# A graph layer on one core: attention's last pass written out by itself, with the output weight prepared inside it

## The chip, the cores and the metric

The kernel runs on one core of a Trainium2 chip. The metric is the device time of one execution in microseconds (us). Three executions before the change took 1634.94, 1631.38 and 1641.88 us; the median is 1634.94 us.

## What is computed

Cut to what matters, the layer is a normalisation, the sum of a graph convolution and a random-feature attention, and a quantised feed-forward block:

```python
xn = _layernorm(x)                                        # 1250 nodes x 1024
x  = x + gnn(xn, edge_weight, W, b, src, dst) + mix(xn)   # attention below
x  = x + ffn(_layernorm(x), w_gate, w_up, w_down)

# mix: 16 heads of 64, m = 256 random features
Q, K, V = heads(x @ wq.T), heads(x @ wk.T), heads(x @ wv.T)
phi(u)  = concat([cos(u @ rf.T), sin(u @ rf.T)]) * exp(-|u|^2 / 2) / sqrt(m)
KV      = einsum('bhnd,bhnv->bhdv', phi(K), V)
out     = einsum('bhnd,bhdv->bhnv', phi(Q), KV) / max(phi(Q) . sum_n phi(K), 1e-6)
return out @ wo.T
```

## The kernel before, in words

Four functions run one behind the other, each as a block with a barrier of all engines at its end: `node_stage` (normalisation and edge sums), `attention_stage`, `output_stage` (the product with `wo`, the addition to x, histograms of the edges for the norms) and `feed_forward_stage`. The change lies in the second and third, and in where some tensors of the fourth stand.

Wherever float32 precision is wanted, an operand is split: ScalarE (ACT) copies the raw values to a rounded type (the "high" part, `w_high`, `high`), VectorE (DVE) subtracts to get the rest (the "low" part, `w_low`, `low`), and TensorE (PE) does three products, high x high, high x low, low x high.

**`attention_stage`** holds all of x, high and low, in `xa` (128 partitions, 2 x 8 x 1250 values). Eight passes of a hardware loop (`Fori(0, JP)`, JP = 8) handle two heads each. The 1250 nodes go in ten tiles of 125, in chunks of 500, 500 and 250 (`CH`). The order on every engine is written by hand in two tables. `K_PLAN` goes with the first half of a pass (features of K, and their product with V into `acc`), and it projects Q of the same pass in its gaps. `Q_PLAN` goes with the second half, in seven steps: steps 0 to 5 begin with `angles(c, m)` (the products of Q with the random features, chunk c, into the PSUM banks `fea`), and the entries behind it are

- `("p", m, c, first, end)`: matmuls of the projection m (0 is Q, 1 is K, 2 is V) of chunk c. In `Q_PLAN` they are K and V of the next pass;
- `("n", m)`: squared norms of m by matmuls with two columns (`hsel`), then the exponential on ACT;
- `("out", c, h)`: the product of Q's features with KV for chunk c and head h (`output` on PE, `scaled` on DVE);
- `("o", c)`: transposes of the result on PE, copied by ACT into `ot`;
- `("v", c)`: transposes and scaling of V; `("k",)`: the first angles of the next pass;
- `("w", m)`: splitting of a weight for a later pass.

Between angles and output lies a chain over two engines for each of 12 units (chunk, feature half m, head): `rounded` (ACT), `remainder` (DVE, two instructions), `q_sincos` (ACT, two activations, sine and cosine, into `qf`). `output` of a chunk needs all four of its units. `qf` has room for one chunk, so `q_sincos` of chunk c and head h waits until `output(c-1, h)` has read it. `rounded` and `remainder` have two buffers, `fea` and `gen` three PSUM banks each.

SyncE's queue (SP) loads the raw weights of later passes into `w_raw` (three slots) and stores `ot` to `o_scr` at the end of each pass. Since the last pass is an iteration like the others, it projects K and V of a pass that doesn't come (the index of the weight wraps round, `% JP`), and loads and splits three more weights.

**`output_stage`** loads the eight rows of blocks of `wo` into four slots, splits each on ACT and DVE into its own `wt`, computes eight small steps on the edge table (`tile_f`, `row_f`, `wpart`), and only then splits the first tile of attention's result (`of`, loaded behind `wo`); ten tiles of 2 x 24 matmuls follow.

Each float32 matmul stands in the trace as two records (the 16 matmuls of one `output` as 32), a matmul on split operands as one.

## Time and profile before

| | |
|---|---|
| median of three runs | 1634.94 us (1631.38 to 1641.88) |
| the profiled execution | 1639.13 us, span in the trace 1637.4 us |
| TensorE busy | 1417.8 us, 87% of the span |
| VectorE, ScalarE, GpSimd busy | 61%, 45%, 9% |
| granted TensorE clock, mean | 0.923 of full |

The span is what the trace covers; the execution's own time is 1.7 us longer. A busy share says that an engine had instructions in flight, not that it did useful work or set the time: what counts in a stretch is which engine the others wait for. In a timeline row of matmuls, the busy times of neighbours overlap by some tenths of a microsecond; lengths of chains are taken from start to start.

### The profile page before, as it was taken

The page shows a single profiled execution, that of the slowest core. Times are in us where ns is not written, and L with a number is a line of the kernel's source. Part 1 is how long each engine was busy: PE and PEld are TensorE (multiplying, and loading weights), DVE is VectorE, ACT ScalarE, POOL GpSimd, SP SyncE. Part 2 cuts the span into 40 slices and gives each one's busy share as a digit, 9 for nine tenths or more (in the row PEclk, how much of TensorE's full clock was granted, in tenths as well). Part 3 has the DMA queues.
Part 4 walks back from the last instruction along what each step waited for, and adds up shares of the span by engine and source line. Part 5 has one row for each costly group of instructions (what it writes and reads, how often), then busy time and mean ns, then how long its engine had stood idle before and what let it go on. Part 6 is the DMA issues. An engine that isn't in the chain of part 4 may idle for free. (4 is left out here: it accounts for less than half of the span.)

```text
span 1637.4 us, 29537 instructions
## 1 busy us (share of the span) xinstructions
PE 1417.8 (87%) x9854; PEld 1127.8 (69%) x9855; DVE 995.4 (61%) x1967; ACT 733.8 (45%) x1130; POOL 146.5 (9%) x254
## 2 busy tenths in 40 slices
PE   2998989759999999999999999999929995789993
PEld 1776767646786878778687786877818884566662
DVE  6777777646547384573936638375466666655553
ACT  3232232244556565564655546655420015544443
POOL 4343434400000000000000000000010000000000
PEclk9899999969999999999999999999959997989997
DMA  4212121250000010100101000010064446222121
GB/s 149 75 64 95 63 98 57 76 206 26 1 27 28 13 41 0 46 8 13 41 0 54 0 26 29 10 44 0 26 213 153 153 153 225 98 80 71 59 77 51
DMA packets 51170, 108.38 MB, mean 66 GB/s; under 512 B 16610, under 2 KB 31202, under 8 KB 50756
## 3 DMA queue, kind: packets, MB, share of 16 engines
q1 hardware_dynamic: 51140, 108.01, 19.5%
q8 instruction: 16, 0.26, 0.1%
q14 instruction: 14, 0.11, 0.0%
HBM read 75.75 MB, written 32.25 MB: 66 GB/s over the span
## 5 line engine op out<-in xcount | busy, mean ns | idle before, releaser
L1050 PE MATMUL a_psg<-a_x,a_wt 128*128 128x500 f32 (+1 forms) x1872 | 426.4, 377 | 16.0 <-DVE a_x L911 10.4
L1050 PEld LDWEIGHTS a_psg<-a_x,a_wt 128*128 128x128 f32 x1872 | 329.1, 201 | 88.0 <-issue 28.6
L803 ACT ACTIVATE a_qf<-a_r 125x512 f32<-125x512 f32 (+2 forms) x176 | 102.9, 585 | 170.4 <-PE a_psa L1145 105.5
L379 DVE TENSOR_SCALAR n_ohs<-n_iotas,n_edget 125x1256 bf16<-125x1256 int16 x236 | 130.0, 551 | 45.6 <-issue 29.2
L1145 PEld LDWEIGHTS a_psa<-a_kv,a_qf 128*125 128x125 f32 x1280 | 145.3, 189 | 6.6 <-issue 4.7
L1145 PE MATMUL a_psa<-a_kv,a_qf 128*125 128x65 f32 x1280 | 145.6, 271 | 3.4 <-ACT a_qf L804 3.4
L923 DVE SCALAR_TENSOR_TENSOR a_r<-a_u,a_psf 125x512 f32<-125x512 f32 (+2 forms) x178 | 111.8, 628 | 43.2 <-ACT a_u L795 41.6
L795 ACT ACTIVATE a_u<-a_psf,a_cround 125x512 f32<-125x512 f32 (+2 forms) x178 | 108.8, 645 | 64.8 <-PE a_psf L1090 40.1
L466 PE MATMUL n_psa<-n_ohd,n_ohs 125*128 125x75 bf16 x2320 | 106.4, 206 | 24.4 <-DVE n_ohd L382 19.2
L1401 PE MATMUL o_pso<-o_wt,o_oh 128*125 128x512 f32 x480 | 116.2, 402 | 3.9 <-DVE o_oh L1330 3.9
L804 ACT ACTIVATE a_qf<-a_u,a_cquarter 125x512 f32<-125x512 f32 (+2 forms) x176 | 117.2, 666 | 0.0
L286 ACT ACTIVATE n_sums<-n_psa 125x375 f32<-125x375 f32 x100 | 43.0, 482 | 165.3 <-PE n_psa L472 162.2
L466 PEld LDWEIGHTS n_psa<-n_ohd,n_ohs 125*128 125x128 bf16 x2320 | 93.3, 103 | 32.4 <-DVE n_ohd L382 31.0
L1401 PEld LDWEIGHTS o_pso<-o_wt,o_oh 128*125 128x125 f32 x480 | 90.0, 189 | 26.0 <-issue 3.9
L447 PE MATMUL n_psy<-n_whi,n_xt 128*125 128x512 f32 x320 | 87.7, 412 | 14.1 <-DVE n_xt L401 14.1
L963 DVE TENSOR_TENSOR a_kl<-a_qf,a_kh 125x1024 fp32r<-125x1024 f32 x80 | 98.1, 1226 | 2.8
L850 DVE TENSOR_TENSOR a_wt<-a_wraw,a_wt 128x1024 fp32r<-128x1024 f32 x29 | 35.4, 1223 | 95.6 <-ACT a_wt L747 95.5
L382 DVE SCALAR_TENSOR_TENSOR n_ohd<-n_nodes,n_edget,n_wpart 125x75 bf16<-125x75 f32 x236 | 84.7, 359 | 10.5 <-POOL n_nodes L233 10.5
L447 PEld LDWEIGHTS n_psy<-n_whi,n_xt 128*125 128x125 f32 x320 | 58.8, 191 | 28.2 <-DVE n_xt L401 15.0
L1270 POOL MEMSET o_zero<- 1x125 bf16 x1 | 0.2, 195 | 868.2 <-POOLq L511 868.2
L926 DVE TENSOR_SCALAR a_u<-a_r 125x512 int32<-125x512 int32 (+2 forms) x178 | 71.3, 400 | 6.1
L1110 PE MATMUL a_psa<-a_kh,a_vh 125*65 125x512 f32 x160 | 66.1, 413 | 9.9 <-DVE a_kl L963 9.9
(266 smaller groups left out, 2149.3 us busy)
## 6 DMA issues: line engine op xcount, KB each, us to landing
f_araw<-at_scr SPq DMA_DIRECT2D x12, 625.0 KB, 8.9
at_scr<-n_at SPq DMA_DIRECT2D x50, 125.0 KB, 1.9
n_xin<-in_x_dram SPq DMA_DIRECT2D x12, 512.0 KB, 4.3
o_x<-in_x_dram SPq DMA_DIRECT2D x12, 512.0 KB, 4.1
f_xin<-x_scr SPq DMA_DIRECT2D x12, 512.0 KB, 4.2
o_of<-o_scr SPq DMA_DIRECT2D x12, 500.0 KB, 6.1
a_wraw<-in_wk_dram SPq DMA_DIRECT2D x11, 512.0 KB, 3.2
a_wraw<-in_wv_dram SPq DMA_DIRECT2D x11, 512.0 KB, 3.9
```

Source lines behind the costliest of these rows:

```text
L379: nc.vector.tensor_scalar(oh_s[par][:, h, :], iota_s[:, :], edge_t[:, 0, bass.ds(c, 1)], None, ALU.is_equal)
L382: nc.vector.scalar_tensor_tensor(out=oh_d[par][:, h, :].rearrange("p (m d) -> p m d", m=PARTS), in0=nodes[par][:, :, :], scalar=edge_t[:, ...
L447: ins = nc.tensor.matmul(ps_y[b][:, :], xt[s][:, part, k, :], w[:, k, b * 512:(b + 1) * 512], start=(m == 0 and k == 0), stop=(m == 2 and ...
L466: ins = nc.tensor.matmul(ps_a[par][j // 5][:, (j % 5) * PARTS * WIN:(j % 5 + 1) * PARTS * WIN], oh_s[par][:, h, j * TR:j * TR + P], oh_d[p ...
L795: nc.scalar.activation(ub[n % 2][0:rows, 0:size], fea[UNIT[n] % 3][0:rows, 0:size], ACT.Identity, bias=c_round[0:rows, 0:1]).then_inc(s_u, 1)
L803: nc.scalar.activation(sin_out, rb[n % 2][0:rows, 0:size], ACT.Sin, scale=-TWO_PI)
L804: nc.scalar.activation(cos_out, ub[n % 2][0:rows, 0:size], ACT.Sin, bias=c_quarter[0:rows, 0:1], scale=-TWO_PI).then_inc(s_sc, 1)
L923: nc.vector.scalar_tensor_tensor(out=r, in0=u, scalar=ROUND, in1=fea[UNIT[n] % 3][0:rows, 0:size], op0=ALU.subtract, op1=ALU.subtract).the ...
L963: nc.vector.tensor_tensor(kl[k][:, :, :], kf[k], kh[k][:, :, :].bitcast(F32), ALU.subtract).then_inc(s_kl, 1)
L1050: ins = nc.tensor.matmul(bank[:, 0:size], wt[:, m, pw, k, :], xa[:, px, k, o:o + size], start=(n == 0), stop=(n == MM - 1))
L1145: ins = nc.tensor.matmul(acc[h][0:TR, i * DV:(i + 1) * DV], qf[:, h, f, i * TR:(i + 1) * TR], kv[:, h, f, :], start=(f == 0), stop=(f == N ...
L1401: ins = nc.tensor.matmul(ps_o[2 * s + b], oh[s][:, po, k, :], wt[:, pw, k, b * 512:(b + 1) * 512], start=(a == 0 and k == 0), stop=(a == 2 ...
```

## The change

1. The loop runs seven passes (`Fori(0, LAST)`), and the eighth is written behind it with its own table `LAST_Q`, in place of `Q_PLAN`. This table has no projections of K and V, no norms of K, no V transposes, no angles for a next pass and no `w` entries.
2. ACT has an order of its own in the last second half: `q_sincos` is put closer behind `rounded`, unit by unit, in place of by twos.
3. Entries `("wo", k)` load and split block k of `wo`: SP loads it into slot k % 3 of `w_raw` (k = 0 to 2 when the last weight loads have landed, k = 3 to 7 when block k - 3 has been split), ACT and DVE write it over `xa`, which nobody reads any more once Q is projected. Three of the weight loads of the last pass are gone, and with them their splitting.
4. `output_stage` neither loads nor splits `wo`. Its first transfer is the first tile of attention's result, whose low part DVE computes ahead of the eight steps on the edge table.
5. The tensor `wide` (the former `xa`) lives until the end, and some tensors of `feed_forward_stage` are placed in it.

```diff
+        LAST_Q = [[("n", 0)],
+                  [("wo", 0)],
+                  [("out", 0, 0), ("wo", 1)],
+                  [("out", 0, 1), ("wo", 2)],
+                  [("o", 0), ("out", 1, 0), ("wo", 3)],
+                  [("out", 1, 1), ("wo", 4), ("wo", 5)],
+                  [("o", 1), ("out", 2, 0), ("out", 2, 1), ("wo", 6), ("wo", 7), ("o", 2)]]
...
 # attention, SP
+            def store(j):
+                sp.wait_ge(s_ot, j * 3 + 6)
+                sp.dma_start(o_scr[bass.ds(j, 1), :, :].rearrange("a p n -> p (a n)"), ot[:, :]).then_inc(s_st, 16)
+
+            with sp.Fori(0, LAST) as j:
                 for m in (1, 0, 2):
...
+                store(j)
+            for k in range(KD):
+                if k < 3:
+                    sp.wait_ge(s_raw[k], 16 * (JP + AHEAD[k]))
+                else:
+                    sp.wait_ge(s_wolo, k - 2)
+                sp.dma_start(w_raw[:, k % 3, :], wo[k]).then_inc(s_wo[k % 3], 16)
+            store(LAST)
...
 # attention, ACT and DVE: the new entry
+                if kind == "wo":
+                    k = piece[1]
+                    act.wait_ge(s_wo[k % 3], 16 * (k // 3 + 1))
+                    act.wait_ge(s_gen, j * NG + NS + use(j, ("p", 0, 2, 0, MM)) + 1)
+                    nc.scalar.activation(wo_t[:, 0, k, :], w_raw[:, k % 3, :], ACT.Copy).then_inc(s_wohi, 1)
...
+                if kind == "wo":
+                    k = piece[1]
+                    dve.wait_ge(s_wohi, k + 1)
+                    nc.vector.tensor_tensor(wo_t[:, 1, k, :], w_raw[:, k % 3, :], wo_t[:, 0, k, :].bitcast(F32),
+                                            ALU.subtract).then_inc(s_wolo, 1)
...
 # attention, ACT, second half
+                if last:
+                    act.wait_ge(s_kl, j * NT + NT)
+                    for i in range(7):
+                        c = i // 2
+                        if i < 6:
+                            size = chunk(c)[1]
+                            rounded(j, NT + 2 * i, P, size)
+                            if i % 2 == 0 or c == 0:
+                                rounded(j, NT + 2 * i + 1, P, size)
+                                q_sincos(2 * i)
+                            if i < 2:
+                                q_sincos(2 * i + 1)
+                            elif i % 2 == 1:
+
+                                q_sincos(2 * i - 1)
+                                rounded(j, NT + 2 * i + 1, P, size)
+                                q_sincos(2 * i)
+                                q_sincos(2 * i + 1)
+                        for piece in LAST_Q[i]:
+                            if piece[0] != "out":
+                                read(j, piece)
...
 # every engine
+            with pe.Fori(0, LAST) as j:
+                one_pass(j)
+            one_pass(LAST)
...
 # output_stage, SP
-            for k in range(KD):
-                if k >= 4:
-                    sp.wait_ge(s_wlo, k - 3)
-                sp.dma_start(w_raw[k % 4][:, :], wo[k]).then_inc(s_w[k % 4], 16)
-                if k == KD - 1:
+            for s in range(2):
+                sp.dma_start(of[s][:, :, :], o_scr[:, :, s * TR:(s + 1) * TR].rearrange("j p n -> p j n")
+                             ).then_inc(s_o[s], 16)
+                if s == 0:
                     sp.dma_start(edge_p[:, :, :], edges).then_inc(s_e, 16)
...
+                sp.dma_start(xin_p[s][:, :], x[s]).then_inc(s_x[s], 16)
...
 # output_stage, ACT, DVE and PE
-            for k in range(KD):
-                act.wait_ge(s_w[k % 4], (k // 4 + 1) * 16)
-                nc.scalar.activation(wt[:, 0, k, :], w_raw[k % 4][:, :], ACT.Copy).then_inc(s_whi, 1)
...
-            for k in range(KD):
-                dve.wait_ge(s_whi, k + 1)
-                nc.vector.tensor_tensor(wt[:, 1, k, :], w_raw[k % 4][:, :], wt[:, 0, k, :].bitcast(F32),
-                                        ALU.subtract).then_inc(s_wlo, 1)
+            low(0, 0)
             dve.wait_ge(s_e, 16)
...
-            low(0, 0)
...
-            pe.wait_ge(s_wlo, KD)
```

Three places show how the instructions now stand in a row. First PE in the last second half, around the outputs of chunk 1 (`L1050` are projections, `L1145` outputs, `L1129` angles, `L1066` transposes of the result). Before:

```order
L1032 MATMUL a_psf<-a_hsel,a_sq 125x2 x10
L1050 MATMUL a_psg<-a_x,a_wt 128x500 x24
L1064 REGISTER_ALU
L1066 MATMUL a_psg<-a_ident,a_o 128x125 x4
L1013 REGISTER_ALU x2
L1129 MATMUL a_psf<-a_qt,a_bd 128x250 x6
L1050 MATMUL a_psg<-a_x,a_wt 128x500 x8
L1141 REGISTER_ALU
L1142 REGISTER_ALU
L1145 MATMUL a_psa<-a_kv,a_qf 125x65 x16
L1050 MATMUL a_psg<-a_x,a_wt 128x500 x8
L1145 MATMUL a_psa<-a_kv,a_qf 125x65 x16
```

PE now, from the norms of Q on (`L1208` angles, `L1224` outputs, `L1143` transposes of the result):

```order
L1109 MATMUL a_psf<-a_hsel,a_sq 125x2 x10
L1244 MATMUL a_psa<-a_ident,a_vt 128x65 x8
L1208 MATMUL a_psf<-a_qt,a_bd 128x500 x12
L1224 MATMUL a_psa<-a_kv,a_qf 125x65 x16
L1208 MATMUL a_psf<-a_qt,a_bd 128x500 x6
L1224 MATMUL a_psa<-a_kv,a_qf 125x65 x16
L1208 MATMUL a_psf<-a_qt,a_bd 128x250 x6
L1143 MATMUL a_psg<-a_ident,a_o 128x125 x4
L1224 MATMUL a_psa<-a_kv,a_qf 125x65 x16
L1208 MATMUL a_psf<-a_qt,a_bd 128x250 x6
```

What stood between angles and outputs is gone; the order of those two is kept.

Second SP, from the last instructions of attention's loop to the first transfers of the output stage. Before:

```order
L711 DMA o_scr<-a_ot 128x1250
L703 REGISTER_ALU
L703 COMPARE_AND_BRANCH
L511 UNCONDITIONAL_BRANCH
L1234 UNCONDITIONAL_BRANCH
L1239 DMA o_wraw<-in_wo_dram 128x1024 x8
L1241 DMA o_edge<-in_edges_dram 128x480
L1243 DMA o_of<-o_scr 128x8x125
```

SP now:

```order
L730 COMPARE_AND_BRANCH
L743 DMA a_wraw<-in_wo_dram 128x1024 x8
L728 DMA o_scr<-a_ot 128x1250
L511 UNCONDITIONAL_BRANCH
L1313 UNCONDITIONAL_BRANCH
L1316 DMA o_of<-o_scr 128x8x125
L1319 DMA o_edge<-in_edges_dram 128x480
```

The eight loads of `wo` have moved ahead of the last store, across the barrier, and the first load of attention's result is the stage's first transfer.

Third ACT at the end of the last pass (`L788` writes the high part of a block of `wo`, shown under the name `a_x` of the place; `L831` is `rounded`, `L842` and `L843` are sine and cosine, `L813` copies the result):

```order
L831 ACTIVATE a_u<-a_psf,a_cround 128x250
L842 ACTIVATE a_qf<-a_r 128x250
L843 ACTIVATE a_qf<-a_u,a_cquarter 128x250
L842 ACTIVATE a_qf<-a_r 128x250
L843 ACTIVATE a_qf<-a_u,a_cquarter 128x250
L788 ACTIVATE a_x<-a_wraw 128x1024 x2
L813 ACTIVATE a_ot<-a_psg 128x500
L788 ACTIVATE a_x<-a_wraw 128x1024 x2
L813 ACTIVATE a_ot<-a_psg 128x250
```

Blocks 4 to 7 of `wo` stand around the copies of chunks 1 and 2; the last copy comes behind block 7.

## Rows read from the trace of the kernel before

**Rows 1.** Stretches of the end of attention and of the gap behind: busy time by engine, clock.

```profile
core 0: us, PE busy (x) PEld busy (x) DVE busy (x) ACT busy (x) POOL busy (x), PEclk, DMA share, GB/s
1120.48:1186.96 66.48, 63.86 (x421) 55.26 (x420) 28.13 (x75) 34.25 (x61) 0.00 (x0) 0.92 0.05 16
1186.96:1220.02 33.06, 0.34 (x3) 0.29 (x3) 18.68 (x23) 11.45 (x11) 7.54 (x8) 0.51 0.70 232
```

**Rows 2.** The first stretch, records of L1050 (projections) alone: PE, PEld, clock, DMA share, GB/s.

```profile
1120.48:1186.96 66.48, 33.80 (x145) 26.09 (x144) 0.92 0.05 16
```

**Rows 3.** Timeline of PE, last second half: start, duration, form, idle ahead.

```profile
1120.48 0.95 PE L1129 MATMUL a_psf<-a_qt,a_bd 64*128 64x500 f32 x6
...
1127.28 1.62 PE L1129 MATMUL a_psf<-a_qt,a_bd 64*128 64x500 f32 x6
...
1138.81 3.61 PE L1145 MATMUL a_psa<-a_kv,a_qf 128*125 128x65 f32 x32
...
1186.11 0.43 PE L1066 MATMUL a_psg<-a_ident,a_o 125*128 125x125 f32 x2 [1.65 <-DVE a_o L948]
```

**Rows 4.** Timeline of ACT, last pass: the chain of Q's features, and its last copy.

```profile
1128.93 1.25 ACT L795 ACTIVATE a_u<-a_psf,a_cround 128x500 f32<-128x500 f32 x2 [0.93 <-PE a_psf L1129]
...
1142.45 0.62 ACT L803 ACTIVATE a_qf<-a_r 128x500 f32<-128x500 f32 x1 [3.77 <-PE a_psa L1145]
1142.98 0.70 ACT L804 ACTIVATE a_qf<-a_u,a_cquarter 128x500 f32<-128x500 f32 x1
...
1186.58 0.38 ACT L777 ACTIVATE a_ot<-a_psg 128x250 f32<-128x250 f32 x1 [1.23 <-PE a_psg L1066]
```

**Rows 5.** Timeline of DVE, last pass and start of the output stage.

```profile
1138.21 0.67 DVE L923 SCALAR_TENSOR_TENSOR a_r<-a_u,a_psf 128x500 f32<-128x500 f32 x1 [2.53 <-ACT a_u L795]
1138.92 0.42 DVE L926 TENSOR_SCALAR a_u<-a_r 128x500 int32<-128x500 int32 x1
...
1189.50 1.22 DVE L850 TENSOR_TENSOR a_wt<-a_wraw,a_wt 128x1024 fp32r<-128x1024 f32 x1
...
1215.59 0.32 DVE L1317 TENSOR_SCALAR o_tile<-o_edge 125x320 f32<-125x320 f32 x1
...
1218.69 1.20 DVE L1330 TENSOR_TENSOR o_oh<-o_of,o_oh 128x1000 fp32r<-128x1000 f32 x1
...
1225.97 1.55 DVE L1349 TENSOR_TENSOR o_rhs<-o_oht,o_wpart 125x640 bf16<-125x640 bf16 x2
```

**Rows 6.** Landing times: the tile of attention's result, and a block of weights.

```profile
DMA to landing us min/median/max: 4.2/6.1/9.0
DMA to landing us min/median/max: 3.0/3.3/7.5
```

**Rows 7.** PE in two stretches of the last pass: busy, granted clock, DMA.

```profile
1127.00:1133.00 6.00, 6.00 (x20) 0.50 0.00 0
1133.00:1153.00 20.00, 20.00 (x146) 1.00 0.00 0
```

**Rows 8.** PE and ACT at the start of the output stage, from the timeline.

```profile
1215.82 1.04 ACT L1292 ACTIVATE o_oh<-o_of 128x1000 fp32r<-128x1000 f32 x1 [1.40 <-DMA o_of<-o_scr]
...
1220.02 13.82 PE L1401 MATMUL o_pso<-o_wt,o_oh 128*125 128x512 f32 x48 [3.86 <-DVE o_oh L1330]
...
1235.52 11.37 PE L1401 MATMUL o_pso<-o_wt,o_oh 128*125 128x512 f32 x48
```

**Rows 9.** PE in code outside a loop, attention's start.

```profile
345.38 16.81 PE L1050 MATMUL a_psg<-a_x,a_wt 128*128 128x500 f32 x72 [10.42 <-DVE a_x L911]
```

**Rows 10.** SP's queue at the change of stage.

```profile
1191.37 0.36 SPq L711 DMA_DIRECT2D o_scr<-a_ot  x1
1196.69 11.30 SPq L1239 DMA_DIRECT2D o_wraw<-in_wo_dram  x8
...
1208.51 0.43 SPq L1243 DMA_DIRECT2D o_of<-o_scr  x1
```

**Rows 11.** A transfer four times as long, from the page's DMA issues.

```profile
f_raw<-in_w_up_dram SPq DMA_DIRECT2D x1, 2048.0 KB, 15.8
```

More of the change, by code:

```diff
@@ L591, in attention_stage @@
         s_st = sem("a_stored")
+        s_wo = [sem(f"a_out_weight_loaded{m}") for m in range(3)]
+        s_wohi = sem("a_out_weight_high")
+        s_wolo = sem("a_out_weight_low")
         MM = 3 * KD
@@ L799, in _, with one_pass @@
                 rounded(0, n, TR, 512)
-            with act.Fori(0, JP) as j:
+            def one_pass(j):
+                last = is_last(j)
                 def sincos(n, rows, size, sin_out, cos_out):
@@ L825, in q_sincos @@
                     sincos(NT + n, P, size, qf[:, h, 2 + m, 0:size], qf[:, h, m, 0:size])
[L827 to L844 removed]
+                if last:
[18 more added lines that the diff above has]
+                                read(j, piece)
+                else:
+                    for i in range(7):
+                        if i < 6:
+                            for n in (2 * i, 2 * i + 1):
+                                rounded(j, NT + n, P, chunk(i // 2)[1])
+                            if i == 0:
+                                act.wait_ge(s_kl, j * NT + NT)
+                            if i not in (2, 4):
+                                q_sincos(2 * i)
+                                q_sincos(2 * i + 1)
+                        for piece in Q_PLAN[i]:
+                            if piece[0] == "out":
+                                if i < 6:
+                                    q_sincos(2 * i + piece[2])
+                            elif piece[0] == "k":
+                                for n in range(2):
+                                    rounded(j + 1, n, TR, 512)
+                            else:
+                                read(j, piece)
@@ L931, in _, with one_pass @@
                 remainder(0, n, TR, 512)
-            with dve.Fori(0, JP) as j:
+            def one_pass(j):
+                last = is_last(j)
                 def scaled(c, h):
@@ L980, in _ @@
                         ins.then_inc(s_kve, 1)
-                    for piece in Q_PLAN[i]:
+                    for piece in (LAST_Q if last else Q_PLAN)[i]:
                         if piece[0] == "out":
@@ L990, in _ @@
                                 remainder(j + 1, n, TR, 512)
+            with dve.Fori(0, LAST) as j:
+                one_pass(j)
+            one_pass(LAST)
         @block.tensor
@@ L1035, in do @@
                     return
-                g, g0 = use(piece)
-                bank = gen[(g0 if j is None else g) % 3]
+                g = use(j, piece)
+                bank = gen[g % 3]
                 if kind != "p" or piece[3] == 0:
-                    free(j, g0 if j is None else g)
+                    free(j, g)
                 if kind == "p":
@@ L1098, in _, with one_pass @@
             k_angles(0, 0)
-            with pe.Fori(0, JP) as j:
+            def one_pass(j):
+                last = is_last(j)
                 for t in range(NT + 2):
@@ L1151, in _ @@
                         angles(i // 2, i % 2)
-                    for piece in Q_PLAN[i]:
+                    for piece in (LAST_Q if last else Q_PLAN)[i]:
                         if piece[0] == "out":
@@ L1212, in output_stage @@
         ps_h = [ctx.enter_context(nc.psum_tensor(f"o_psh{s}", [TR, 512], F32)) for s in range(2)]
-        s_w = [sem(f"o_w_loaded{s}") for s in range(4)]
         s_o = [sem(f"o_o_loaded{s}") for s in range(2)]
@@ L1438, in feed_forward_stage, with in_wide @@
         wsc = sb("f_wsc", [P, 3], F32)
-        yh = sb("f_yh", [TR, NT, D], F32R)
+        place = [0]
+        def in_wide(rows, size):
+            place[0] += size
+            return wide[0:rows, place[0] - size:place[0]]
+        yh = in_wide(TR, NT * D).rearrange("p (t n) -> p t n", t=NT)
         bias_p = sb("f_bias", [P, D], F32)
         bias = bias_p[0:TR, :]
-        a_raw_p = [sb(f"f_araw{s}", [P, WPT, NT, WIN], F32) for s in range(2)]
+        a_raw_p = [in_wide(P, WPT * NT * WIN).bitcast(F32).rearrange("p (w j d) -> p w j d", w=WPT, j=NT)
+                   for s in range(2)]
         a_raw = [a[0:TR, :, :, :] for a in a_raw_p]
```

144 lines of the change are left out of this document (64 added, 80 removed).

## The prediction

> **What bounds the kernel now.** I read the busy time by stretch first, and in it the two stretches that the change touches [rows 1]. From the first angles of the last second half (1120.48) to the last copy of attention's result (about 1186.96) PE is busy for 63.86 of 66.48 us: PE bounds this stretch. From there to the first product of the output stage (1220.02) pass 33.06 us in which PE does nothing of weight: this is a chain over SP, DMA, ACT and DVE. The two ask for different readings. In the first one must see how much of PE's work is useless, and then what is late once it is gone; in the second which link ends last.
>
> In the first, projections fill 33.80 us [rows 2]. All those projections are of K and V for a pass that doesn't come. The timeline of PE shows the outputs between them [rows 3], and those of ACT and DVE show the chain that feeds the outputs, today covered: ACT waits 3.77 us for an output before it may write the next sine [rows 4].
>
> **Part 1: the last second half.** PE loses the 33.8 us of projections, and about 5 us of norms of K, V transposes and next angles. That work was also the cover of the chain `rounded`, `remainder`, `q_sincos`, `output`. So the new length isn't 66.5 - 38.8 = 27.7 us, but that of the chain, which I walk through at PE's full clock, from 0 at 1120.48:
>
> - To the first output. Nothing changes up to the exponential, since ACT's own queue sets it. ACT is free at 1128.0: 7.5. Its next two roundings, at 1128.93, waited 0.93 us for angles that stood behind twelve projections; now they follow at once: 1.25 [rows 4]. Then a table load 1.28 and four activations. A sine and a cosine of 500 columns end 1.2 us after the start (0.62 and 0.70, overlapping) and take 1.15 in a row: 2.35. The output of chunk 0 starts at 12.5 (with 0.1 for links); today it starts at 18.3 (1138.81) [rows 3].
> - Two outputs at 3.4 each (3.61 for the last, pipeline included), 0.9 of angles between: the second ends at 20.4.
> - Now `qf` must be refilled: sine and cosine of the head just read 1.2, a rounding 0.65, the remainder's two instructions 0.67 and 0.42 [rows 5], the last pair 1.2, with links of some 0.1; in front of the next output PE does the transposes of chunk 0, 0.5, when DVE has scaled it (1.24 behind the remainder). Together 4.9: output (1,0) starts at 25.3.
> - 3.4, angles 0.6, 3.6: output (1,1) ends at 32.9.
> - The same refill for 250 columns: 0.8, 0.4, 0.7 and the scaling 1.25, transposes 0.5: 3.7. The two short outputs 3.6 (half of 3.61 each). That is 40.2.
> - Scaling 1.1, transposes 0.43 [rows 3] and, on ACT, block 7 of `wo` ahead of the last copy. Its load can only be issued when block 4 has been split, and block 4 is split behind the last sines, at about 37.7; with 3.3 us to land [rows 6] and 1.06 to convert, ACT gets to the copy at 42.1. With 0.4 the copy ends at 42.5.
>
> So the new table costs 42.5 at full clock, against 66.5: **-24.0**. The splitting of `wo` is eight times 1.06 on ACT and eight times 1.22 on DVE (as the splitting of a weight [rows 5]), 18 us of work that I cost at 0.4. What hides it are the outputs: blocks 0 to 3 lie on both engines while PE computes an output that they have already fed, blocks 4 to 6 in the last two outputs. If that cover failed wholly, each block would cost up to 1.1 on the chain, 9 us. The wait of SP for a split block has only further loads of `wo` and the last store behind it, and block 4 is split before that store.
>
> The clock is the part that isn't in this sum. In the last pass the granted clock fell to 0.50 behind the matmuls of two columns, and stayed there for 6 us while dense projections ran; 20 us at full clock followed [rows 7]. The norms of Q and the small transposes still stand there, and now no projections follow but waits. So the first output starts at half clock. What a climb from half clock costs, the output stage shows: its first tile takes 13.82 us, the second 11.37 [rows 8], 2.45 more. There are three pauses of 3 to 5 us in front of outputs, so up to 7.3; each pause needn't lead to a fall. Two records of angles tell what half clock costs that form, 1.62 against 0.95 [rows 3]. No output ran at half clock here: its price lies between nothing (if something else than the array limits it) and double. I take 4 of the 7.3 us, since the first fall is nearly certain and the others each even. The length becomes 46.5, the gain **-20.0**, with -24 and -5 (all outputs at double time, below) as ends.
>
> The first half of the last pass, and the seven passes before, keep their instructions. The new copy of the pass is executed once; attention's start, also outside a loop, shows 72 matmuls in 16.81 us without a gap [rows 9], 0.23 each, as in the loop. I cost it at 0.
>
> **Part 2: the gap.** Of the 33.06 us, from the last copy:
>
> - 4.41 to the issue of the store (1191.37) [rows 10], because SP stood at the load of a weight that waits for the splitting that ends at 1190.72 [rows 5]. That wait goes; I leave 0.15.
> - 5.32 from the store to the first transfer of the next stage (1196.69): landing and barrier. It stays.
> - 11.8 from there to the issue of the first tile of `of` (1208.51). It goes wholly.
> - 7.31 from that issue to ACT's copy at 1215.82 [rows 8]. Tiles of this kind land in 4.2 to 9.0 us, median 6.1 [rows 6]. Nothing is ahead of it any more, the same transfers follow it: 6.1.
> - 1.04 for the high part, then DVE. Today DVE comes to the low part only at 1218.69, after eight edge steps that take 3.1 us [rows 5]; now the low part comes first: 1.2, plus links 0.2.
>
> Sum now: 0.15 + 5.32 + 6.1 + 1.04 + 1.2 + 0.2 = 14.0, that is **-19.0**; with landing at 4.2 it is -20.9, at 9.0 it is -16.1. What is moved behind the low part: the edge steps, 3.1 us, and behind them the low part of the second tile and its one-hots, today from 1219.89 to 1227.52, 7.6 [rows 5]. PE needs their result only behind its first tile, 13.8 us after its start, so they are covered with 3 us to spare (3.1 and 7.6 make 10.7). The tile starts at half clock as today.
>
> The moves of tensors in the feed-forward stage change no instruction: 0.
>
> **Sum.** -20.0 - 19.0 = -39.0. The profiled execution took 1639.13 us, 4.2 more than the median of 1634.94; the difference applies to both, so the forecast is 1634.9 - 39 = **1596 us**. Its own range is 1589 to 1604: the ends of part 1 without the extreme, the landing, and the spread of the runs shown, 3 to 7 us on either side of the median.
>
> **Rivals.**
>
> 1. *PE's work is the measure after all.* If the chain were shorter than I make it, the gain would approach the removed 38.8 us: 1634.9 - 38.8 - 19 = 1577. Against it stands a count that needs no links: the outputs of neighbouring chunks share `qf`, and ACT already waits 3.77 us for an output today. Chance 0.04.
> 2. *Half clock throughout.* PE is then busy less than two thirds of the stretch, in bursts. Outputs at double time add 17.1 us to the chain, angles 1.8: 42.5 + 18.9 = 61.4, a gain of 5; with part 2, 1634.9 - 24 = 1611. For it: the fall to 0.50 and its long stay under dense work [rows 7]. Against it: in 1133 to 1153 the outputs, with angles and projections between, held the full clock, and two outputs in a row are 7 us of dense work. Chance 0.17, its milder forms (1604 to 1611) included.
> 3. *The loads of `wo` become the bound.* Blocks 3 to 7 each wait for the splitting of the one three before, and on ACT's queue roundings and sines stand behind a block that isn't there. One round is landing, 1.06 and 1.22. With 3.3 us that is 5.6, five in a row 28 us, spread over the 28 us after block 2 could be split: covered. It decides when a landing passes about 6; the median of weight loads is 3.3 and the longest 7.5 [rows 6]. Slower than before it becomes at 15.8, the time of a transfer of 2 MB [rows 11]: 5 x 18.1 = 90 behind the first 14, 104 in place of 66.5, so 1634.9 + 38 - 19 = 1654. The queue is empty in this stretch, so chance 0.02.
> 4. *It doesn't do what it says.* Were the new pass to issue the old projections, only part 2 and the missing third splitting would show: 1634.9 - 19 = 1616. The order of instructions shows them gone. Chance 0.02.
>
> Rival 2 is also where a page bears on the case. The Trainium skill, in "TensorE: Matmul & The Clock Gate", section "HAM oscillation — how this bites in real kernels", tells of a kernel whose short bursts of matmuls alternate with waits, so that every burst starts cold. Taken at its word for every output here it gives the 1611 of rival 2; my own sum, in which bursts of 7 us recover, gives 1596. The trace agrees with the fall, and doesn't show the alternation.
>
> **How the numbers follow.** The forecast's case has 0.75, the rivals 0.04, 0.17, 0.02 and 0.02. The likeliest is 1596. To leave out no more than 2 in 10 the range goes from 1588, short of rival 1, to 1607, half-way into rival 2. A measurement of this kernel can tell about 1%, 16 us. Faster by over 1% are all cases but the third, the fourth near the edge, and an unforeseen rest: 0.94; within 1% 0.04; slower by over 1% 0.02.
>
> **What would show it.** In the new trace: from the first angles behind the last projection of Q to the last copy 44 to 50 us (part 1), with PE idle some 15 us of it in front of outputs (1,0) and (2,0), waiting for sines and scalings; the first output about 12.5 us after the angles; a clock of 0.50 around it. ACT's conversions of `wo` should stand beside running outputs, and the only one that waits for its load should be block 7. From the last copy to the first product of the output stage 14 us, of which about 6 for the landing. PE should not wait for one-hots behind the first tile. The forecast is wrong if an output takes 6 us or more more than once, if ACT waits for blocks before the seventh, or if the seven passes in the loop grow.

## The result, and the profile after

The changed kernel takes 1609.71 us, median of four runs (1607.17 to 1611.27), beside 1638.41 us (1631.38 to 1644.97) of the kernel before: ratio 0.9835, 95% interval 0.9804 to 0.9865. It is faster, as forecast, but by 1.65% where 2.4% was forecast, and 1609.7 lies 2.7 us above the range. The profiled executions took 1639.13 before and 1611.27 after: -27.86 in place of -39.0. The base moved too: its fourth execution, beside the change, took 1644.97, which puts its median 3.5 us above the 1634.94 from which I counted.

The same two stretches as in [rows 1], from the first angles of the last second half to the end of the last copy, and from there to the first product of the output stage. Columns: length, busy time of each engine with its count, clock, DMA.

```profile
core 0: us, PE busy (x) PEld busy (x) DVE busy (x) ACT busy (x) POOL busy (x), PEclk, DMA share, GB/s
1118.77:1180.08 61.31, 47.31 (x235) 43.03 (x234) 27.63 (x67) 31.33 (x52) 0.00 (x0) 0.53 0.14 43
1180.08:1191.78 11.70, 0.34 (x3) 0.29 (x3) 4.04 (x3) 1.04 (x2) 6.54 (x8) 0.50 0.75 242
```

The first stretch went from 66.48 to 61.31 us, though 186 matmul records are gone from it; the second from 33.06 to 11.70. The clock says why the first gave so little: 0.53 in place of 0.92. The whole difference is -5.17 and -21.36, -1.71 ahead of them (the first angles start at 1118.77, not 1120.48, with the same instructions), and +0.3 behind.

PE's timeline of the first stretch, which answers [rows 3] (`L1208` angles, `L1224` outputs, `L1143` transposes; in brackets the idle time ahead, and who ended it):

```profile
1118.77 0.95 PE L1208 MATMUL a_psf<-a_qt,a_bd 64*128 64x500 f32 x6
...
1127.72 1.62 PE L1208 MATMUL a_psf<-a_qt,a_bd 64*128 64x500 f32 x6 [3.10 <-DVE a_r L993]
1131.15 6.95 PE L1224 MATMUL a_psa<-a_kv,a_qf 128*125 128x65 f32 x32 [1.81 <-ACT a_qf L843]
1138.04 1.62 PE L1208 MATMUL a_psf<-a_qt,a_bd 64*128 64x500 f32 x6
1139.59 6.98 PE L1224 MATMUL a_psa<-a_kv,a_qf 128*125 128x65 f32 x32
1146.50 1.00 PE L1208 MATMUL a_psf<-a_qt,a_bd 64*128 64x250 f32 x6
1151.06 1.07 PE L1143 MATMUL a_psg<-a_ident,a_o 125*128 125x125 f32 x4 [3.56 <-DVE a_o L1021]
...
1170.92 6.83 PE L1224 MATMUL a_psa<-a_kv,a_qf 128*125 128x65 f32 x32
```

Every output takes 6.8 to 7.0 us where it took 3.61; for chunk 2 that is its two short outputs together. The chain itself is the one that I walked through: the first output starts 12.38 us behind the first angles (forecast 12.5). The clock by stretch answers [rows 7] (columns: length, PE's busy time with its count, granted clock, DMA share, GB/s):

```profile
1112.00:1122.00 10.00, 9.57 (x67) 1.00 0.01 2
1122.00:1126.00 4.00, 2.25 (x14) 0.54 0.00 0
1126.00:1131.00 5.00, 1.62 (x6) 0.50 0.00 0
1131.00:1146.00 15.00, 14.85 (x69) 0.50 0.22 71
1146.00:1162.00 16.00, 12.44 (x63) 0.50 0.10 33
...
1194.00:1198.00 4.00, 4.00 (x12) 0.57 0.62 213
1198.00:1220.00 22.00, 22.00 (x136) 1.00 0.30 96
```

The clock falls behind the matmuls of two columns, as before. No wait of PE is needed for that fall: in the kernel before PE was busy all through it (same columns as in [rows 1]):

```profile
1126.00:1128.00 2.00, 2.00 (x16) 1.79 (x18) 0.61 (x2) 1.97 (x3) 0.00 (x0) 0.59 0.00 0
```

But now it doesn't come back: from 1131 to 1146 PE is busy for 14.85 of 15 us with outputs and angles, and stays at 0.50, the 1.2 GHz level. Only the dense tile of the output stage brings it back.

ACT in the same pass and at the start of the output stage answers [rows 4] and [rows 8]:

```profile
1130.92 1.04 ACT L788 ACTIVATE a_x<-a_wraw 128x1024 fp32r<-128x1024 f32 x1
...
1138.14 0.62 ACT L842 ACTIVATE a_qf<-a_r 128x500 f32<-128x500 f32 x1 [5.06 <-PE a_psa L1224]
...
1175.75 1.06 ACT L788 ACTIVATE a_x<-a_wraw 128x1024 fp32r<-128x1024 f32 x1 [2.77 <-DMA a_wraw<-in_wo_dram]
1179.70 0.38 ACT L813 ACTIVATE a_ot<-a_psg 128x250 f32<-128x250 f32 x1 [2.90 <-PE a_psg L1143]
1187.73 1.04 ACT L1363 ACTIVATE o_oh<-o_of 128x1000 fp32r<-128x1000 f32 x1 [7.65 <-DMA o_of<-o_scr]
```

`wo` is no bound: block 7 alone waits for its load, and the copy behind it still waits 2.90 us for PE. ACT waits 5.06 us for an output where it waited 3.77.

The gap is read from SP's queue, which answers [rows 10], and from DVE and POOL at its end. SP:

```profile
1180.11 0.35 SPq L728 DMA_DIRECT2D o_scr<-a_ot  x1
1183.97 0.38 SPq L1316 DMA_DIRECT2D o_of<-o_scr  x1
```

DVE, the low part of the first tile (its other tiles take 1.20, as [rows 5] show):

```profile
1188.80 2.85 DVE L1384 TENSOR_TENSOR o_oh<-o_of,o_oh 128x1000 fp32r<-128x1000 f32 x1 [7.66 <-ACT o_oh L1363]
```

POOL beside it:

```profile
1188.74 1.85 POOL L1355 CAST o_iotap<-o_iotap 125x2000 f32<-125x2000 int32 x1
```

Store 0.03 behind the copy, 3.86 to the first transfer (5.32 before), 3.76 to ACT's high part, 1.07 for it, 2.85 for the low part, 0.13: 11.7.

### The profile page after: what moved, and what is told of

The parts are those of the page before. It is cut to its first block and busy times, and to the rows that moved or that the text cites. A ratio compares the mean times of both kernels' runs of the same rounds, so it can differ in the third digit from the quotient of the medians.

```text
span 1609.5 us, 28907 instructions
## 1 busy us (share of the span) xinstructions
PE 1394.9 (87%) x9668; PEld 1110.7 (69%) x9669; DVE 985.0 (61%) x1946; ACT 719.6 (45%) x1112; POOL 146.8 (9%) x254
## 5 line engine op out<-in xcount | busy, mean ns | idle before, releaser
L1127 PE MATMUL a_psg<-a_x,a_wt 128*128 128x500 f32 (+1 forms) x1728 | 389.7, 374 | 17.3 <-DVE a_x L981 12.0
L1127 PEld LDWEIGHTS a_psg<-a_x,a_wt 128*128 128x128 f32 x1728 | 300.6, 199 | 83.5 <-issue 27.3
L842 ACT ACTIVATE a_qf<-a_r 125x512 f32<-125x512 f32 (+2 forms) x176 | 102.9, 585 | 177.1 <-PE a_psa L1224 114.5
L1224 PEld LDWEIGHTS a_psa<-a_kv,a_qf 128*125 128x125 f32 x1280 | 161.2, 207 | 9.1 <-issue 7.4
L1224 PE MATMUL a_psa<-a_kv,a_qf 128*125 128x65 f32 x1280 | 162.0, 289 | 4.8 <-ACT a_qf L843 4.8
L831 ACT ACTIVATE a_u<-a_psf,a_cround 125x512 f32<-125x512 f32 (+2 forms) x176 | 107.5, 643 | 61.0 <-PE a_psf L1167 40.5
L1466 PE MATMUL o_pso<-a_x,o_oh 128*125 128x512 f32 x480 | 116.9, 403 | 7.0 <-DVE o_oh L1384 7.0
L843 ACT ACTIVATE a_qf<-a_u,a_cquarter 125x512 f32<-125x512 f32 (+2 forms) x176 | 117.1, 665 | 0.0
L1466 PEld LDWEIGHTS o_pso<-a_x,o_oh 128*125 128x125 f32 x480 | 90.2, 190 | 29.6 <-issue 7.0
L1891 PE MATMUL f_psa<-a_x 125*125 125x512 f32 x360 | 91.2, 403 | 6.0 <-DVE f_z L1805 6.0
L1891 PEld LDWEIGHTS f_psa<-a_x 125*125 125x125 f32 x360 | 67.7, 189 | 23.2 <-issue 6.1
L915 DVE TENSOR_TENSOR a_wt<-a_wraw,a_wt 128x1024 fp32r<-128x1024 f32 x26 | 31.7, 1223 | 82.7 <-ACT a_wt L778 82.6
```

The lines of the kernel that those rows point to most:

```text
L831: nc.scalar.activation(ub[n % 2][0:rows, 0:size], fea[unit(j, n) % 3][0:rows, 0:size], ACT.Identity, bias=c_round[0:rows, 0:1]).then_inc(s ...
L842: nc.scalar.activation(sin_out, rb[n % 2][0:rows, 0:size], ACT.Sin, scale=-TWO_PI)
L843: nc.scalar.activation(cos_out, ub[n % 2][0:rows, 0:size], ACT.Sin, bias=c_quarter[0:rows, 0:1], scale=-TWO_PI).then_inc(s_sc, 1)
L1127: ins = nc.tensor.matmul(bank[:, 0:size], wt[:, m, pw, k, :], xa[:, px, k, o:o + size], start=(n == 0), stop=(n == MM - 1))
L1224: ins = nc.tensor.matmul(acc[h][0:TR, i * DV:(i + 1) * DV], qf[:, h, f, i * TR:(i + 1) * TR], kv[:, h, f, :], start=(f == 0), stop=(f == N ...
L1466: ins = nc.tensor.matmul(ps_o[2 * s + b], oh[s][:, po, k, :], wt[:, pw, k, b * 512:(b + 1) * 512], start=(a == 0 and k == 0), stop=(a == 2 ...
```

## Experiments

Theory A: the chain is as forecast, and only PE's clock is missing. Theory B: the chain has a cost of its own that the forecast lacks (waits, links, the splitting of `wo`, code outside a loop). "The stretch" is always from the first angles to the end of the last copy. Ratios are to the kernel before beside it. Fillers are matmuls whose result nobody reads; the output is computed as before. The expectations give the letters anew each time: in those of e1 to e3, theory C says that PE's pauses alone hold the clock down, and in that of e9 this is theory B.

**e1, dense fillers in PE's waits.**

```diff
+                def fill(count, bank, dense=True):
+                    for k in range(count):
+                        if dense:
+                            nc.tensor.matmul(gen[bank][:, 0:500], wt[:, 0, 0, k % KD, :], qt[:, 0, 0:500],
+                                             start=True, stop=True)
+                        else:
+                            nc.tensor.matmul(gen[bank][0:TR, 0:2], sq[:, 0:TR], hsel[:, :], start=True, stop=True)
...
+                FILLS = {('behind angles', 0): 8, ('before angles', 2): 12, ('out', 0, 0): 6, ('o', 0): 14, ('o', 1): 12, ('o', 2): 4}
```

> The changed kernel with 56 more matmuls on PE in the last second half whose result nobody reads: the shape of a projection (128x128 weights, 500 columns), 8 behind the first angles, 12 ahead of the third, 6 ahead of the first output, 14, 12 and 4 ahead of the three groups of transposes of the result, mostly where PE waits now. Theory A (the outputs, 65 columns wide, can't bring the clock back, dense matmuls can): the clock is at 1.00 from about the first output on, an output of 16 takes 3.6 us in place of 6.95, and from the first angles to the last copy pass 45 to 51 us in place of 61.3; the run is 10 to 16 us faster than the changed kernel's 1609.7. Theory B (the outputs are slow for another reason than the clock, such as weight loads against the conversions of wo): outputs stay at 6.9 us and the run is 0 to 10 us slower than the changed kernel. Theory C (it is the pauses alone that hold the clock down): as A here; the run with small matmuls tells it apart.

1592.72 us (1591.76 to 1595.02), ratio 0.9753 (0.9723 to 0.9783). The stretch, and the gap:

```profile
1116.65:1160.54 43.89, 41.67 (x291) 35.59 (x290) 27.58 (x67) 31.26 (x52) 0.00 (x0) 0.96 0.18 61
1160.54:1171.72 11.18, 0.34 (x3) 0.29 (x3) 3.84 (x3) 1.04 (x2) 6.55 (x8) 0.67 0.77 254
```

PE around the outputs of chunk 0, with the fillers (`L1202`) ahead of them:

```profile
1123.03 4.54 PE L1202 MATMUL a_psg<-a_qt,a_wt 128*128 128x500 f32 x12
...
1129.85 3.61 PE L1232 MATMUL a_psa<-a_kv,a_qf 128*125 128x65 f32 x32
...
1134.26 3.71 PE L1232 MATMUL a_psa<-a_kv,a_qf 128*125 128x65 f32 x32
```

More work on PE makes the stretch 17.4 us shorter, to 43.9; my chain at full clock was 42.5. Theory A holds. Theory B has 1.4 us left. Whether theory C is the truth in it, e1 can't say, since the fillers both close the pauses and are dense.

**e3, the same pauses filled with matmuls of two columns.** The calls are `fill(count, bank, False)`, 37 matmuls in all. Is it the pauses alone?

> The changed kernel with additional matmuls in the same places, but of two columns (as the norms), 37 of them (74 records), enough to keep PE's queue busy in the pauses at half clock. Theory A: the clock stays at 0.50, outputs at 6.9 us, 61 to 64 us from the first angles to the last copy, total within 4 us of the changed kernel. Theory C (no pauses, so the clock comes back): outputs at 3.6 us and 45 to 51 us. Theory B: as A.

1606.55 us (1603.15 to 1609.73), 0.9827 (0.9791 to 0.9864). The stretch:

```profile
1116.79:1180.70 63.91, 63.06 (x309) 59.03 (x308) 27.70 (x67) 31.43 (x52) 0.00 (x0) 0.52 0.13 42
```

PE is busy for 63.06 of 63.91 us, and the clock is 0.52. So an engine without pauses isn't enough; what it runs counts, and theory C falls. The time is that of the changed kernel within its spread.

**e2, only the fillers up to the first output** (the `FILLS` of e1 without `('o', 0)`, `('o', 1)` and `('o', 2)`). Do outputs hold a clock that is up?

> The same additional dense matmuls, but only the 26 ahead of the first output. Theory A with outputs too thin to hold a clock either: outputs of chunk 0 begin at 3.6 us and the clock falls again behind them or in the pause; 53 to 58 us from the first angles to the last copy. Theory C: the two outputs of chunk 0 run at full clock, the pause of 4 us behind them makes the clock fall, and the four later ones are at half: 53 to 55 us. Theory B: 61 to 65 us.

1607.39 us (1602.45 to 1610.59), 0.9838 (0.9798 to 0.9878); the stretch 54.1. PE's timeline:

```profile
1136.60 3.71 PE L1232 MATMUL a_psa<-a_kv,a_qf 128*125 128x65 f32 x32
1140.24 0.61 PE L1216 MATMUL a_psf<-a_qt,a_bd 64*128 64x250 f32 x6
1144.80 1.07 PE L1143 MATMUL a_psg<-a_ident,a_o 125*128 125x125 f32 x4 [3.95 <-DVE a_o L1021]
1145.66 6.83 PE L1232 MATMUL a_psa<-a_kv,a_qf 128*125 128x65 f32 x32
```

Outputs hold the full clock (two of them, 8.6 us with the angles). After a wait of 3.95 us it falls, and then the same outputs don't raise it again. The spread of the executions (1602.45 to 1610.59) takes in the changed kernel's 1609.71: here only the trace tells.

**e7, only the late fillers** (`('o', 0)`, `('o', 1)`, `('o', 2)`): can the clock be brought back in mid-stretch?

> Dense filling matmuls only in the later pauses (14, 12 and 4 ahead of the three groups of transposes), none ahead of the first output. If dense work brings the clock back wherever it stands: the two outputs of chunk 0 at 6.9 us, the fill at half clock takes 5 to 6 us and delays the transposes by 1 to 3, and the four later outputs run at 3.6: 50 to 54 us from the first angles to the last copy, 1601. If 14 dense matmuls are too few to bring it back: 63 to 66 us, 1613.

1601.50 us (1600.65 to 1607.52), 0.9813 (0.9778 to 0.9848); the stretch 52.2. PE's timeline:

```profile
1140.43 6.98 PE L1232 MATMUL a_psa<-a_kv,a_qf 128*125 128x65 f32 x32
...
1148.27 5.45 PE L1202 MATMUL a_psg<-a_qt,a_wt 128*128 128x500 f32 x14
1153.55 0.59 PE L1143 MATMUL a_psg<-a_ident,a_o 125*128 125x125 f32 x4
1153.98 3.61 PE L1232 MATMUL a_psa<-a_kv,a_qf 128*125 128x65 f32 x32
```

15 us of outputs and angles didn't do it; the 14 fillers did, in the 5.45 us that they took. They differ from the outputs in more than one thing: 500 columns in place of 65, and rounded operands (one record for a matmul) in place of float32 (two). From the angles, which have 500 columns and rounded operands too, they differ in their 128 rows for 64 and in standing 14 in a row. Which of these counts, no run separates.

**e9, half of the fillers.**

```diff
-                FILLS = {('behind angles', 0): 8, ('before angles', 2): 12, ('out', 0, 0): 6, ('o', 0): 14, ('o', 1): 12, ('o', 2): 4}
+                FILLS = {('before angles', 2): 7, ('out', 0, 0): 3, ('o', 0): 7, ('o', 1): 6, ('o', 2): 2}
```

> The changed kernel with about half of the dense fillers (25 instead of 56 matmuls of 128x128 by 500 columns, whose results nobody reads): none behind the first angles, 7 ahead of angles 2, 3 ahead of the first output, and 7, 6 and 2 ahead of the products of the three last outputs. Theory A (the pass is slow because TensorE's clock, once at 0.50, isn't raised by angles and outputs, and dense columns bring it back): the answer depends on the dose. If half is enough, the stretch from the first angles to the last copy takes 44 to 47 us (all fillers 43.9) and outputs take 3.6 to 3.7 us; if it is not, some outputs take near 7 us and the stretch comes out between 47 and 56 us (the two partial fills gave 52.2 and 54.1). Theory B (only the length of TensorE's pauses counts): the stretch stays near 61 us, since half of each pause is left.

1601.21 us (1590.56 to 1602.26), 0.9772 (0.9726 to 0.9819); the stretch 48.6, which is the second of my two cases (47 to 56, some outputs near 7 us). In PE's timeline the first pair is fast. Then the clock falls, not in the pause of 2.17 us but behind it, while PE is busy: it is 1.00 until 1149 and 0.50 from 1150 on, in the midst of an output, which so takes 5.45 us. It comes back late:

```profile
1147.59 0.62 PE L1143 MATMUL a_psg<-a_ident,a_o 125*128 125x125 f32 x4 [2.17 <-DVE a_o L1021]
1148.04 5.45 PE L1232 MATMUL a_psa<-a_kv,a_qf 128*125 128x65 f32 x32
...
1154.36 6.98 PE L1232 MATMUL a_psa<-a_kv,a_qf 128*125 128x65 f32 x32
...
1165.28 3.61 PE L1232 MATMUL a_psa<-a_kv,a_qf 128*125 128x65 f32 x32
```

Six fillers (2.55 us) stand ahead of that return, where e7 had 14. The four executions took 1590.56, 1600.91 (the profiled one), 1601.51 and 1602.26 us: with half of the fillers one execution came near e1's 1592.72. Its mean clock was 0.935 where the others had 0.927 or 0.928; it has no trace of its own.

**e6, e1 with ACT's old order by twos** (point 2 of the change undone).

```diff
-                            rounded(j, NT + 2 * i, P, size)
-                            if i % 2 == 0 or c == 0:
...
+                            for n in (2 * i, 2 * i + 1):
+                                rounded(j, NT + n, P, size)
+                            for n in (2 * i, 2 * i + 1):
+                                q_sincos(n)
```

> The version with dense filling matmuls, but in the last second half ScalarE works by twos, as in the passes of the loop: both roundings, then both pairs of sine and cosine. The second pair of a chunk's first step then waits for the second output of the chunk before, and the third rounding stands behind it, so the refill between chunks grows by a rounding and a pair that now overlap: 1.0 to 1.8 us for the chunk of 500 and 0.7 to 1.2 for that of 250. From the first angles to the last copy 45.5 to 47 us in place of 43.9. If the order doesn't matter, 43.9.

1602.37 us (1601.23 to 1608.5), 0.9816 (0.9781 to 0.9852); the stretch 54.6, and I had expected 45.5 to 47. PE's timeline:

```profile
1142.57 1.00 PE L1208 MATMUL a_psf<-a_qt,a_bd 64*128 64x250 f32 x6 [4.19 <-DVE a_r L985]
...
1163.06 6.06 PE L1224 MATMUL a_psa<-a_kv,a_qf 128*125 128x65 f32 x32
```

By twos, the roundings of the next step stand on ACT behind a sine that waits for an output, so the remainder, and with it the angles that need its PSUM bank, come late. PE waits 4.19 us, later 3.34, and part of the clock is lost as well. The old order costs 10.7 us in this kernel, but not by itself: the 14 fillers (4.94 us, mostly at half clock) now come behind the late angles and hold up the next output. DVE had its input ready at 1145.06 and ACT at 1145.31, yet the transposes ahead of it start at 1148.29, so some 3 us are the fillers' own. What the order is worth without fillers, no run shows. I had read it as a detail.

**e4, the new pass without the move of `wo`** (the `wo` entries of `LAST_Q` and the loads on SP out, the output stage loads and splits as before).

> The new last pass without the entries for wo; the output stage loads and splits wo as before, ahead of the edge steps (four slots, two of them those of x, so that the two loads of x come behind the last splittings). If the conversions cost nothing in the pass: 60.5 to 61.3 us from the first angles to the last copy, as in the changed kernel (61.3). If they were on the chain: 53 to 58. The gap up to the first product is 28.5 to 29.5 us (33.06 before, less the wait of the store for the splitting). In total about 9.5 us faster than before, 17 slower than the changed kernel.

1623.93 us (1620.1 to 1626.83), 0.9942 (0.9921 to 0.9963). The two stretches:

```profile
1114.83:1176.14 61.31, 46.56 (x235) 42.66 (x234) 19.51 (x59) 23.88 (x44) 0.00 (x0) 0.55 0.00 1
1176.14:1202.49 26.35, 0.34 (x2) 0.28 (x3) 14.32 (x18) 10.53 (x11) 8.61 (x8) 0.50 0.80 271
```

61.31, as with the splitting: eight blocks on ACT and DVE and their loads cost nothing in the pass. The move is worth 26.35 - 11.70 = 14.7 us, all in the gap (14.2 by the medians). I had expected a gap of 28.5 to 29.5: besides the store's wait, the step from the store to the next transfer shrank, to 3.36 us (1176.23 to 1179.59) from 5.32.

**e10, e1 with the splitting laid bare.**

```diff
-                  [("o", 1), ("out", 2, 0), ("out", 2, 1), ("wo", 6), ("wo", 7), ("o", 2)]]
+                  [("o", 1), ("out", 2, 0), ("out", 2, 1)] + [("wo", k) for k in range(KD)] + [("o", 2)]]
```

(and the other `wo` entries out.)

> The changed kernel with all 56 fillers (results read by nobody), and all of ScalarE's work on the output weight (the rounding of its blocks) moved behind the last output's step, so that it stands uncovered, ahead of the last copy. With conversions of 1.04 us each for eight blocks, and loads of blocks that wait for a buffer which the splitting of an earlier one gives back: the prediction's statement that the weight's work is worth 9 us if its cover is gone gives 43.9 + 8 to 10, so a stretch of 52 to 54 us; with the loads of the later blocks, some 5.6 us a round, laid bare as well, 54 to 60 us. The rival: ScalarE's work on the weight is free anyway, since ScalarE waits 5 to 6 us for each output, and the stretch stays at 44 to 46 us.

1603.69 us (1600.85 to 1608.56), 0.9816 (0.9782 to 0.9851); the stretch 56.4, 12.5 more than e1 and within the second of the two expectations. ACT at the end:

```profile
1153.93 2.94 ACT L788 ACTIVATE a_x<-a_wraw 128x1024 fp32r<-128x1024 f32 x3
1162.43 1.06 ACT L788 ACTIVATE a_x<-a_wraw 128x1024 fp32r<-128x1024 f32 x1 [5.56 <-DMA a_wraw<-in_wo_dram]
...
1171.30 0.36 ACT L813 ACTIVATE a_ot<-a_psg 128x250 f32<-128x250 f32 x1
```

The price without cover was put at 9 us in the prediction; it is 12.5, because the rounds of loads are bare too: ACT waits 9.1 us for them (5.56, 0.95, 1.28 and 1.29).

**e8, the kernel before with its eighth pass written out** behind seven iterations, nothing else.

```diff
-            with pe.Fori(0, JP) as j:
+            def one_pass(j):
...
+            with pe.Fori(0, JP - 1) as j:
+                one_pass(j)
+            one_pass(JP - 1)
```

> The kernel before with one thing changed: its eighth pass is written behind a loop of seven, on PE, ACT and DVE, with the same plan and the same work. If straight code costs nothing: within 2 us of the kernel before (a pass is 98.8 to 101.9 us long by where the clock falls in it), and 33 us in the gap behind. If fetching the new code costs: gaps on PE in the last pass that the loop's passes don't have, and up to 5 us more.

1634.13 us (1630.16 to 1637.8), ratio 1.0001 (0.9983 to 1.0019). The copy costs nothing that can be measured.

**e5, e1 with 16 fillers in PE's wait of the output stage** (`nc.tensor.matmul(ps_o[3], wt[:, 0, k % KD, 0:TR], wt[:, 0, k % KD, 0:512], ...)` ahead of its first tile).

> The version with dense filling matmuls at all places, and 16 more (125x512, result unread) at the start of the output stage, where PE waits some 7 us for the first tile of attention's result. If the clock comes back there as it did in the last pass, the first tile takes 11.4 to 11.9 us in place of 12.75 to 14.06, and the run is 1 to 2.5 us faster than the version without them (1592.7): 1591. If the 16 end later than the wait (at half clock 0.42 us each, 6.7 us), the start of the first tile slips by the rest, under 1 us.

1590.53 us (1586.35 to 1596.47), 0.9738 (0.9707 to 0.9768). The stretch is 43.9 again, and the first tile takes 11.46 us where e1's took 12.75. The runs don't tell e5 from e1.

**e11 and e12, DVE's long low part.** In e5 the low part takes 2.78 us, beside POOL's cast of 1.85. e11 puts the casts ahead of the memsets, e12 lets them wait for the low part:

```diff
 # e11, output stage, POOL: ahead of the memsets, and out behind them
+            pool.wait_ge(s_cst, 3)
+            nc.gpsimd.tensor_copy(iota_t[:, :, :], iota_t[:, :, :].bitcast(I32)).then_inc(s_cst, 1)
+            nc.gpsimd.tensor_copy(iota_p[:, :, :], iota_p[:, :, :].bitcast(I32)).then_inc(s_cst, 1)
 # e12
             pool.wait_ge(s_cst, 6)
+            pool.wait_ge(s_olo, 1)
```

> The kernel of e5 (all dense fillers, results read by nobody) with GpSimd's order in the output stage changed: its two casts directly behind the iotas, and its three memsets after them, so that no cast but a memset runs while VectorE computes the low part of the first tile. Theory (VectorE is slowed by GpSimd's cast beside it): the low part takes 1.20 us in place of 2.78, and the first product of the stage starts 9.8 us behind the last copy in place of 11.35. Rival (any work of GpSimd beside it slows VectorE): the low part stays at 2 to 2.8 us. In time 1.6 us, which the rounds can't resolve; the profile must tell.

> The kernel of e5 (all dense fillers, results read by nobody) with GpSimd's two casts in the output stage waiting for the low part of the first tile, so that GpSimd does nothing beside it. Both theories: the low part takes 1.20 us, the first product starts 9.8 us behind the last copy in place of 11.35; the edge steps wait 2.2 us more for the casts, which the first tile of 12 to 13 us covers. If the low part still takes over 2 us, the cause is not GpSimd but something else in that stretch (transfers at 0.7 of the DMA engines' time), and both theories fall.

e11 1590.36 us (1588.09 to 1591.6), 0.9726 (0.9702 to 0.9749); e12 1593.37 (1589.93 to 1596.47), 0.9748 (0.9719 to 0.9776). DVE in e11:

```profile
1173.13 1.20 DVE L1399 TENSOR_TENSOR o_oh<-o_of,o_oh 128x1000 fp32r<-128x1000 f32 x1 [7.48 <-ACT o_oh L1378]
```

POOL in e11:

```profile
1172.93 1.96 POOL L1370 MEMSET o_xo<- 128x1024 f32 x2
```

The memsets of 1.96 us beside it cost DVE nothing; with nothing of POOL beside it (e12) it takes 1.20 as well. So it is the cast. In e11 the gap became 10.75, not 9.8: e5's fillers then ended last, by some 0.9 us. In e12 it was 9.72, but PE waited 1.62 us for one-hots behind the first tile, and its second tile took 12.62. Either way the gain doesn't show in the runs.

## Why the prediction was wrong, point by point

**The step that failed is the clock allowance of part 1**, 4 us, with its reason: a pause needn't lead to a fall, and bursts of 7 us recover. It measured 17.4 (61.31 for e1's 43.89). The first fall came as forecast, and then nothing brought the clock back: 0.50 from there to the end of the stretch, and the 61.31 us of rival 2 (61.4 us, 1611 us; chance 0.17). That they meet within 0.1 us is luck: rival 2 had 42.5 and 18.9, the runs show 43.9 and 17.4. I had taken the 20 us at full clock in [rows 7] as evidence that outputs hold and regain it. They hold it (e2); the regaining was done by the projections that the change removes: in [rows 7] the clock is 0.50 while the first of 24 projections run and 1.00 from 1133 on, still among them, and fillers of their shape do the same in e7. I costed those projections as cover of the chain, not as what kept the clock up. "Two outputs in a row are 7 us of dense work" was asserted from no row.

**The chain at full clock** (42.5) was nearly right: 43.9 in e1. First output at 12.38 after the change, refills of 4.95 and 3.93 in e1 (forecast 4.9 and 3.7), outputs 3.61 and 3.71. It also rests on ACT's new order, without which e1 is 10.7 us longer, in part by its own fillers (e6).

**The price of an output at half clock**, bounded between nothing and double, is 1.93 times (6.95 to 3.61), as rival 2 took it.

**The splitting of `wo`** at 0.4: right in the pass (e4), with block 7 the only one to wait for its load. The price if uncovered was too low (e10).

**The gap**: 14.0 forecast, 11.70 measured. The landing was mis-sized: 3.76, below the 4.2 that I took as its best case, for 6.1. So was the step from the store to the next transfer, 3.86 for the 5.32 that "stays"; e4 has 3.36. Before, a load of a weight had been issued 0.63 us ahead of the store (1190.74), and now none; that this is the cause is not shown. Against that the low part took 2.85 for 1.2, since the move put it beside a cast of POOL that formerly ran beside other work.

**The copy of the pass** at 0: right (e8). The 1.71 us ahead of the stretch were in no term. They are no effect of the change that could be shown: with the same instructions ahead, the first angles start at 1114.83 in e4 and at 1122.50 in e9.

Together: +14.8 in the stretch (61.3 for 46.5), -2.3 in the gap, -1.7 ahead, +0.3 behind, that is 11.1 of the 11.1 between -39.0 and -27.9. The other 2.6 us of the median come from my taking the profiled execution to stand 4.2 us above the median in both kernels: after the change it stands 1.6 above.

What the signs said: loads no bound, no wait for one-hots, the first output at 12.4 us, a clock of 0.50 around it: right. The lengths (44 to 50 and 14, measured 61.3 and 11.7) were not. PE was idle for 13.6 us ahead of its instructions, about the 15 forecast, but only 7.0 of them in front of outputs (1,0) and (2,0), where I had put them all. The sentence "the forecast is wrong if an output takes 6 us or more more than once" named the way in which it failed.

A page had described half of this. The Trainium skill, "TensorE: Matmul & The Clock Gate", section "HAM oscillation — how this bites in real kernels", puts the loss on waits between bursts. The trace agrees for a fall (e2, behind 3.95 us), but not for the one that cost most here, which needs no wait (1126 to 1128 in the kernel before), and the changed kernel doesn't alternate: it stays at 0.50. Filling the waits with anything, as one might conclude, doesn't help (e3).

**A version that beats both.** The dense fillers: e5 and e11, 1590.5 and 1590.4 us, 2.6 and 2.7% below the kernel before. That is some 19 us below the change by the times, and 16 to 18 by the ratios to the kernel before beside each. e1, with the fillers of the pass alone, is at 1592.7.

## What to carry to other kernels

Before useless or movable matmuls are taken out, see from the clock by stretch what they do beside their result: work that seems to be only in the way can be what brings TensorE back to full clock for the short matmuls that stay. When a stretch becomes a chain with waits, write the forecast as two sums, at full and at half clock, and ask from rows which kinds of matmul were running when the clock last rose. Where transfers or barriers are pulled forward, list also what runs on the other engines at the new time.

## What the runs showed of the hardware

- Float32 matmuls of 65 columns, back to back with angles for 15 us, left the granted clock at 0.50; at 1.00 they kept it there for over 8 us. Behind 14 matmuls of 128 rows and 500 columns (5.45 us) it was back at full in e7, and behind six (2.55 us) in e9; with every filler in, it was at 0.50 for a time behind the norms and rose in the next 12 (e1, 4.54 us where 12 take 2.96). Matmuls of two columns that kept PE busy 99% of a stretch did not raise it (e3).
- The clock fell in a wait (e2), while PE was busy behind a wait (e9), and behind matmuls of two columns without any wait (0.59 from 1126 to 1128, PE busy 2.00 of 2.00 us, kernel before).
- At half clock an output takes 6.95 us for 3.61, angles 1.62 for 0.95.
- VectorE's subtraction of two SBUF operands ended 1.05 us behind the end of GpSimd's cast (e5: cast until 1174.60, low part until 1175.65) and 1.06 in the changed kernel: it did little until the cast was over. A memset beside it cost nothing. The cast too is slower beside such subtractions: 2.84 us in e4 and 2.85 in the kernel before, for 1.85. The Trainium skill, "SBUF — State Buffer", section "Who interferes with whom", says that a VectorE instruction with two SBUF inputs contends with a GpSimd instruction that reads SBUF, and not with one that only writes it; the traces agree in both halves.
- A pass of attention written out behind the loop costs nothing: ratio 1.0001 (0.9983 to 1.0019).
